# Attention stage of a four-layer kernel: output projections ahead of the weighing, the first copy of the running maximum on ScalarE, and two other reorderings

**Profile.** The page is one execution under the profiler, slowest core; times in us unless marked ns, Lnnn a source line. Parts: engine busy times, 40 slices in busy tenths (PEclk is TensorE's granted clock), DMA queues, the critical chain, the costliest instruction groups (busy, mean ns, idle before and its releaser), DMA issues. The chain is left out here.

```text
span 2739.8 us, 34963 instructions
## 1 busy us (share of the span) xinstructions
PE 2556.9 (93%) x11097; PEld 1899.7 (69%) x11097; DVE 2151.0 (79%) x3110; ACT 1840.8 (67%) x2253; POOL 1944.1 (71%) x1416
## 2 busy tenths in 40 slices
PE   7987999899999999999999999999999999986998
PEld 2334777677777777777777777777777777764777
DVE  5767666588888888888888888888888888886365
ACT  2234332588778877887887788778777877885255
POOL 2544888278767877777787678778777877878466
PEclk9998999999999999999999999999999999997999
DMA  2002555176666756666776676677666766663722
GB/s 70 0 0 82 153 168 164 56 156 145 156 136 145 158 128 154 144 147 129 153 158 141 140 149 149 130 152 149 141 135 155 155 142 136 139 143 85 258 67 57
DMA packets 194359, 358.14 MB, mean 131 GB/s; under 512 B 62766, under 2 KB 118305, under 8 KB 193922
## 3 DMA queue, kind: packets, MB, share of 16 engines
q0 software_dynamic: 57408, 205.43, 39.5%
q1 hardware_dynamic: 136770, 150.48, 17.6%
HBM read 64.95 MB, written 27.55 MB: 34 GB/s over the span
## 5 line engine op out<-in xcount | busy, mean ns | idle before, releaser
L2140 POOL TENSOR_TENSOR at_p_lo<-at_prob,at_p_hi 128x512 fp32r<-128x512 f32 (+1 forms) x563 | 1000.9, 1782 | 465.7 <-issue 194.2
L1990 DVE TENSOR_TENSOR at_top<-at_psum_s,at_top 128x512 f32<-128x512 f32 x960 | 662.0, 690 | 139.3 <-ACT at_prob L1895 110.8
L1895 ACT ACTIVATE at_prob<-at_psum_s 128x1024 f32<-128x1024 f32 x512 | 521.8, 1019 | 264.8 <-PE at_psum_s L883 262.0
L1977 DVE TENSOR_TENSOR at_prob<-at_prob,at_psum_m 128x1024 f32<-128x1024 f32 x512 | 604.4, 1212 | 2.7 <-PE at_psum_m L1796 2.7
L1901 ACT ACTIVATE at_prob<-at_prob 128x1024 f32<-128x1024 f32 x512 | 538.3, 1051 | 45.3 <-DVE at_prob L1977 44.3
L1908 ACT ACTIVATE at_p_hi<-at_prob 128x512 fp32r<-128x512 f32 (+1 forms) x563 | 438.3, 787 | 33.3 <-PE at_psum_o L883 6.6
L881 PE MATMUL at_psum_s<-at_q_hi,sw_gate_up_hi 128*128 128x512 f32 x1024 | 409.0, 399 | 17.7 <-DVE at_q_lo L1969 11.8
L881 PE MATMUL at_psum_o<-at_p_hi,at_v_hi 128*128 128x512 f32 x768 | 407.6, 531 | 4.0 <-POOL at_p_lo L2140 4.0
L883 PE MATMUL at_psum_s<-at_q_hi,sw_gate_up_lo 128*128 128x512 f32 x1024 | 400.7, 391 | 0.0
L882 PE MATMUL at_psum_s<-at_q_lo,sw_gate_up_hi 128*128 128x512 f32 x1024 | 400.0, 391 | 0.0
L2162 POOL DMA_DIRECT2D at_sums<-at_prob x378 | 365.9, 968 | 12.6 <-DMA at_sums<-at_prob 7.9
(11 more groups left out here) (351 smaller groups left out, 4526.5 us busy)
## 6 DMA issues: line engine op xcount, KB each, us to landing
at_sums<-at_prob POOLq DMA_DIRECT2D x378, 512.0 KB, 5.3
at_sums<-at_prob SPq DMA_DIRECT2D x126, 512.0 KB, 2.9
ef_gate_up<-in_ef_gate_up SPq DMA_DIRECT2D x8, 1024.0 KB, 14.0
at_wq_split<-lf_pieces SPq DMA_DIRECT2D x8, 512.0 KB, 3.0
at_wk_split<-lf_pieces SPq DMA_DIRECT2D x8, 512.0 KB, 4.8
at_wv_split<-lf_pieces SPq DMA_DIRECT2D x8, 512.0 KB, 3.0
at_wo_split<-lf_pieces SPq DMA_DIRECT2D x8, 512.0 KB, 3.9
ef_down<-in_ef_down SPq DMA_DIRECT2D x8, 512.0 KB, 12.7
```

The lines of the kernel that those rows point to most:

```text
L1895: nc.scalar.activation(pair(u, c, half), psum_s[:, 2 * half:2 * half + 2, :], ACT.Copy).then_inc(kept, 1)
L1977: nc.vector.tensor_tensor(part, part, psum_m[:].unsqueeze(1).to_broadcast([P, 2, BT]), ALU.subtract).then_inc(shifted, 1)
L1990: nc.vector.tensor_tensor(top[:, u % 2, :], psum_s[:, t, :], top[:, u % 2, :], ALU.max).then_inc(maxed, 1)
L2140: nc.gpsimd.tensor_tensor(p_lo[:, at, :], prob[:, n % CHUNK_RING, t:t + count, :], p_hi[:, at, :].bitcast(F32), ALU.subtract).then_inc(p_l ...
```

**Old kernel.**

| | us |
|---|---|
| median of 3 runs | 2739.18 (2738.57 to 2741.32) |
| the profiled execution, its own time | 2741.63 |
| span of its trace | 2739.8 |
| PE busy | 2556.9 (93%) |
| DVE busy | 2151.0 (79%) |
| ACT busy | 1840.8 (67%) |
| POOL busy | 1944.1 (71%) |
| PE busy in 900 to 1100 us | 191.47 of 200.00, granted clock 1.00 |

**Computes.**

```python
x = x + _L0_attn_ref(_layernorm(x), ...)     # time mixing
x = x + _L0_ffn_ref(_layernorm(x), ...)      # experts of low rank
x = x + _L1_attn_ref(_layernorm(x), ...)     # this one
x = x + _L1_ffn_ref(_layernorm(x), ...)      # routed experts

def _L1_attn_ref(x, wq_codes, wq_scales, bq, ...):
    q = _mxfp4_matmul(x, wq_codes, wq_scales) + bq      # k and v alike
    q = q.reshape(B, S, NUM_HEADS, HEAD_DIM)            # 16 heads of 128
    scores = jnp.einsum('bqhd,bkhd->bhqk', q, k) / jnp.sqrt(jnp.float32(HEAD_DIM))
    attn = jax.nn.softmax(scores, axis=-1)
    out = jnp.einsum('bhqk,bkhd->bqhd', attn, v).reshape(B, S, NUM_HEADS * HEAD_DIM)
    return _mxfp4_matmul(out, wo_codes, wo_scales) + bo
```

**Modification.** TensorE projects the outputs of unit u-3 before it weighs, instead of after; in the last steps it did so already. ScalarE makes the first copy of the running maximum of each unit, ahead of `keep`, where VectorE did. ScalarE takes the high part of the next unit's q at the start of step 3 instead of after the first half, and the high part of a key block between the halves of a step instead of after both. VectorE takes the low part of q before it sums groups and takes maxima. The additions that make the last unit's row sums are spread over the last steps instead of standing in one. The list `jobs`, and so the order of the banks, stays as it is.

```diff
@@ TensorE @@
-                        if u == U + 1:
-                            for half in outputs(u, c):
-                                project_out(u - 3, half)
+                        for half in outputs(u, c):
+                            project_out(u - 3, half)
                         if 0 <= pu < U:
                             weigh(pu, pc)
                         if c == 0 and 1 <= u <= U:
                             spread_top(u - 1)
-                        if u <= U:
-                            for half in outputs(u, c):
-                                project_out(u - 3, half)
@@ ScalarE, keep @@
                         act.wait_ge(scored, n + 1)
+                        if c == 0 and half == 0:
+                            if u >= 1:
+                                act.wait_ge(maxed, KT * u)
+                            if u >= 2:
+                                act.wait_ge(w_ready, jobs["turn", u - 2] + 1)
+                            if u >= 3:
+                                act.wait_ge(row_sums, 4 * (u - 3) + 2)
+                            nc.scalar.activation(top[:, u % 2, :], psum_s[:, 0, :], ACT.Copy).then_inc(maxed, 1)
                         nc.scalar.activation(pair(u, c, half), psum_s[:, 2 * half:2 * half + 2, :],
                                              ACT.Copy).then_inc(kept, 1)
@@ ScalarE, the steps @@
+                        if c == 3 and u + 1 < U:
+                            project_hi(0, *divmod(u + 1, NB))
                         for half in range(2):
                             if u < U:
                                 keep(u, c, half)
...
-                            if c == 3 and half == 0 and u + 1 < U:
-                                project_hi(0, *divmod(u + 1, NB))
-                        if s < 3:
-                            project_hi(1, 0, s + 1)
-                        if u % NB == NB - 1 and u < U - 1:
-                            project_hi(1, u // NB + 1, c)
+                            if half == 0 and s < 3:
+                                project_hi(1, 0, s + 1)
+                            if half == 0 and u % NB == NB - 1 and u < U - 1:
+                                project_hi(1, u // NB + 1, c)
@@ VectorE, largest @@
-                            if c == 0 and t == 0:
-                                if u >= 3:
-                                    dve.wait_ge(row_sums, 4 * (u - 3) + 2)
-                                nc.vector.tensor_copy(top[:, u % 2, :], psum_s[:, t, :]).then_inc(maxed, 1)
-                            else:
+                            if c > 0 or t > 0:
                                 dve.wait_ge(maxed, n)
@@ VectorE, the steps @@
                             shift(eu, ec, 1)
+                        if c == 3 and u + 1 < U:
+                            project_lo(0, *divmod(u + 1, NB))
                         if c == 3 and 2 <= u < U + 1:
                             sum_groups(u - 2)
                         if u < U:
                             largest(u, c, 0)
                         if c == 0 and 1 <= u <= U:
                             row_max(u - 1)
-                        if c == 3 and u + 1 < U:
-                            project_lo(0, *divmod(u + 1, NB))
...
-                        if s == U * CH + SUB:
-                            last_sums()
+                        if s == U * CH + 3:
+                            last_sums(0)
+                        if 1 <= s - U * CH - 2 < CH:
+                            last_sums(s - U * CH - 2)
```

More of the change, by code:

```diff
@@ L2058, in take_v, with last_sums @@
                         made.then_inc(w_free, 1)
-                    def last_sums():
+                    def last_sums(c):
                         u, n = U - 1, KT * U
                         dve.wait_ge(w_ready, jobs["turn", u] + 1)
[L2064 to L2075, removed]
+                        for half in range(2):
+                            k = 2 * c + half
+                            dve.wait_ge(exp_done, 2 * u * CH + max(k, 1) + 1)
+                            if k == 1:
+                                dve.wait_ge(row_sums, 4 * (u - 1) + 2)
+                            if k > 1:
+                                dve.wait_ge(maxed, n + k - 1)
+                            if k:
+                                nc.vector.tensor_tensor(top[:], pair(u, 0, 0) if k == 1 else top[:], pair(u, c, half),
+                                                        ALU.add).then_inc(maxed, 1)
+                        if c == CH - 1:
+                            dve.wait_ge(maxed, n + 2 * CH - 1)
+                            dve.wait_ge(row_sums, 4 * (u - 1) + 1)
+                            nc.vector.tensor_tensor(acc[:], top[:, 0], top[:, 1], ALU.add).then_inc(folded, 1)
                     first_norm.statistics(dve, LAST)
```

**After the run.** Slower: a run takes 1.7% more time than it did.

| | before | after |
|---|---|---|
| median, us | 2739.0 (2738.57 to 2741.32, 4 runs) | 2785.84 (2781.54 to 2787.38, 4 runs) |
| ratio, 95% interval | | 1.0167 (1.0149 to 1.0184) |
| profiled execution, span of its trace | 2741.63, 2739.8 | 2781.54, 2779.8 |
| PE busy | 2556.9 | 2561.1 (92%) |
| DVE busy | 2151.0 | 2101.1 (76%) |

A forecast was written before the change was run, and what follows sets the result against it. The prediction took TensorE to set the pace, so only its waits move the end. It summed 2739 + 44 - 9 - 10 - 3 - 6 = 2755 and predicted 2754 us, range 2726 to 2772.

The forecast's parts named there:

- The wait for the bank: In 15 units that project keys, TensorE's second output half waits for the key block's bank: 0.75 to about 3.7 us, +44.
- The 0.6 us wait for at_oT_lo goes in those units, -9: In units that project keys, outputs and weighing follow with VectorE ahead, so TensorE's 0.6 us wait for at_oT_lo goes: -9.
- The waits for at_oT_lo: In the other units at_oT_lo follows maxima and additions that never waited for output products; most of 37.3 us stays.
- -10 for the earlier q: Taking q earlier removes most of TensorE's 11.8 us of waits: -10 us.
- -3 for the copy taken off VectorE: VectorE loses 64 copies, but not on TensorE's path: -3 us.
- The additions of the last unit's row sums spread over the last steps, -6: Spreading the last additions shortens the 11.6 us wait at the end, though they delay the last shifts: -6 us.
- The other side: VectorE runs ahead; at_oT_lo and key low part come over 1 us earlier: about 2723 us; chance of any faster result 0.24.

**Why the prediction was wrong.**

**The main cause, outright.** The output products were moved ahead of the weighing, where their second half wants a bank of PSUM that the key block projected just before still holds. In 15 units TensorE stands still for 3.4 us there, and with 14 of these 15 waits the granted clock falls to 0.5, mostly for 3.4 us. With this one part undone the kernel took 2715.28 us against 2785.84: it costs 70.6 us, about 44 as waiting (51.4 us of these waits against 7.3) and about 26 as low clock. The rest of the change gains about 25 us (2715.28 against 2740.82 before). The net is the measured loss of 46.8, or 45.0 by the runs of before that were made beside this one.

**The wait for the bank: right.** The prediction said that it would grow from 0.75 to about 3.7 us in 15 units, +44. It grew to 3.4, and the 15 together from 11.8 to 51.4, +39.6. The reason given was right too: with the low part of the key block taken ahead of the second maxima, the wait was 1.2 us and the time 2724.39.

**The granted clock: this step was missing.** The sum took a wait to cost its own length. It cost about 1.7 times that (39.6 us and 26). In the trace the clock's share is at most 27.3 us. Filling the idle time with 2.8 us of repeated matmuls in each of the 15 units, with the wait for VectorE left as long as it was, made the kernel 26.3 us faster. In the trace before the clock of the middle of the attention (540 to 2440 us) is never below 1.00, and its waits there are 1.4 us at the most. But that trace had hints at the end of the attention. TensorE idled 3.7 us there, and the next matmuls show the slow rate. From its timeline:

```profile
2487.67 0.80 PE L881 MATMUL at_psum_o<-at_p_hi,at_v_hi 128*128 128x512 f32 x1 [3.71 <-POOL at_p_lo L2140]
2488.26 0.63 PE L882 MATMUL at_psum_o<-at_p_lo,at_v_hi 128*128 128x512 f32 x1
```

The second of these takes 0.39 us elsewhere. Shorter waits were followed by the slow rate as well. Behind a wait of 2.8 us that ended at 2451.58 stands this window (length, busy time and count of PE, PEld, DVE, ACT, POOL, then the granted clock, DMA share, GB/s):

```profile
2452.50:2454.50 2.00, 2.00 (x5) 1.20 (x4) 1.85 (x4) 2.00 (x3) 1.22 (x1) 0.50 0.54 219
```

A predicted wait of 3.7 us was to be compared with these. This is the step that failed: the sum put the low clock behind the long waits at nothing, and it cost about 26 us. With the 27 of the trace the sum of 2755 would have read 2782, which lies within the runs of after (2781.54 to 2787.38). That is luck in part, for the sum's other errors cancel: 9 us taken off that were never there, 6 at the start left out, a gain of 6 at the end that was 1, against 4 too much for the bank and 16 too little for the gains in the middle.

**"The 0.6 us wait for at_oT_lo goes in those units, -9": wrong.** There was none in those units, and elsewhere the wait is 0.96 us on average (37.3 us in 39 times), not 0.6. The sum forgot that those units project keys also in the next step, between the scores and the weighing. In the kernel before, the weighing of that step begins with no wait; key projection, then weighing:

```profile
1590.93 0.39 PE L883 MATMUL at_psum_w<-x_hi,at_w_lo 128*128 128x512 f32 x1
1591.16 1.02 PE L1809 MATMUL at_psum_o<-at_prob,at_v 128*128 128x512 f32 x2
```

The waits for at_oT_lo belong to the other units, 37.3 us before and 38.8 after. That those would stay was predicted, and they did: by the order of the instructions VectorE's maxima and additions set them, not the output products.

**The two gains in the middle, -10 for the earlier q and -3 for the copy taken off VectorE: right in kind, too small.** They were read from the waits of the matmuls. But in the trace TensorE's next weights are loaded while the last matmul still runs (at 2514.00 us of the kernel before a matmul of 0.41 us and a load of 0.33 us begin together), so a late operand stops the loading first. Waits of PEld (weight load) in the kernel before, 540 to 2440 us:

```profile
PEld at_psum_s L881 <- DVE at_q_lo L1969: 26.3, 33, 1.2
PEld at_psum_m L1796 <- DVE at_row_top L1998: 13.6, 29, 0.6
```

For PE the same causes stand with 11.8 and 0.5 us. Both lines are gone in the kernel after. The earlier q freed the first; that VectorE has no first copy to make, so that it reaches `row_max` 0.68 us sooner, is what fits the second, though the two were not run apart. Their sum by the list of PEld is 39.9 us, by that of PE 12.3. The gain measured lies between. From the first to the last turn of a maximum (TensorE's transposes for the row maximum) the kernel before took 1940.8 us, and the changed kernel with the outputs put back 1907.5. Of these 33.3 us some 4.6 are the wait for the key block, which fell too, so the two gains are about 29 us, 16 more than the 13 of the sum. The changed kernel took 1975.4, 34.6 more than before: +39.6 for the key block's bank, +26 for the low clock, -29 for these two and +3 for small waits make some 40, so about 5 us stay unexplained.

**The start, not in the sum: +6.** In the first unit the key blocks of steps 1 to 3 are projected behind the scores. ScalarE now waits for them between its two copies, and by the order of the instructions this delays VectorE's second maxima and the low part that the next scores need. Waits of PE, 500 to 540 us, in the kernel after:

```profile
PE at_psum_s L881 <- DVE sw_gate_up_lo L1973: 6.8, 2, 3.8
```

Before, it was 2.0, and the wait for the bank in this unit grew from 0.2 to 2.4. The first turn of a maximum begins at 524.51 us before and at 530.46 after. With the outputs put back it began at 531.3, so this cost is of the rest of the change.

**The additions of the last unit's row sums spread over the last steps, -6: wrong, it gained 0.7.** The wait they were aimed at went, from 11.6 us to 0.2. But the next stage begins only when all engines have finished, and another one finished last. GpSimd, kernel before and then kernel after:

```profile
2510.59 1.59 POOL L2156 TENSOR_TENSOR sw_gate_up_lo<-at_prob,sw_gate_up_hi 128x512 fp32r<-128x512 f32 x1
2517.95 0.31 POOL L2348 MEMSET ef_zeros<- 128x256 f32 x1 [5.77 <-POOLq L1686]
```
```profile
2553.30 1.26 POOL L2160 TENSOR_TENSOR sw_gate_up_lo<-at_prob,sw_gate_up_hi 128x512 fp32r<-128x512 f32 x1
2557.88 0.31 POOL L2352 MEMSET ef_zeros<- 128x256 f32 x1 [3.32 <-POOLq L1686]
```

Three additions now stand ahead of VectorE's last shift, so ScalarE's exponentials and GpSimd's low parts come later, and only then GpSimd splits the next stage's weights, the last thing to end. The next stage begins 3.3 us behind GpSimd's last subtraction, in the kernel after and in the one with the outputs put back alike; in the kernel before VectorE ended last, at 2517.66, and GpSimd had long been done. From the last turn of a maximum (2465.3 and 2505.9) to the next stage (2517.95 and 2557.88) it is 52.7 us before and 52.0 after. The prediction named the delay of the last shifts and followed it on TensorE alone.

**The other side.** The prediction priced its rival at about 2723 us: VectorE runs ahead, 30 us of the waits for at_oT_lo go, and the added wait is 25 us. Its own terms, with -30 in place of the -9, give 2739 + 25 - 30 - 10 - 3 - 6 = 2715. It did not come about in either form: those waits stayed (37.3 and 38.8 us), and the added wait was 39.6. The forecast itself, 2754, is 1 us off its sum of 2755.

**What to carry to other kernels.**

When work is moved forward in an engine's order, list what it claims (here a bank of PSUM, two jobs back) and who frees it at the new time; the wait that results is not bounded by the small one that stands in the old profile. A long wait of TensorE may be paid twice: look for the longest waits in the old trace and for the granted clock behind them, and add the clock's share to the sum. And read gains from the waits of the weight load as well as those of the matmul: here the lists promised 39.9 and 12.3 us, and the gain was about 29.

**What the runs showed of the hardware.**

- Waits of 3.4 us came with a stretch at half the clock in 14 of 15 cases, none of the waits up to 1.5 us in the same part of the attention did. What lies between was seen at the end of the attention: in the kernel before the clock fell behind waits of 2.8, 2.9 and 1.9 us. In 8 of the 14 cases the fall came after the matmuls had begun again, by up to 0.9 us, in 6 before, by up to 0.7 us. So its cost shows in matmuls that wait for nothing: 1.91 instead of 1.02 us for a pair.
- More matmuls made the kernel faster: 24 repeated ones in each of 15 units, in time that was idle, gave 26.3 us.
- At the end of the attention GpSimd is slower beside VectorE. Beside VectorE's additions of two SBUF operands (1.86 us each) GpSimd's copy of a 128x512 piece took 1.60 us and its subtraction 2.12; in the kernel after, where these additions are over by then, 0.61 and 1.27. The Trainium skill, SBUF — State Buffer, "Who interferes with whom", says that a VectorE instruction with two SBUF inputs contends with a GpSimd one that reads SBUF; these durations agree.
